# Stacks of the first head pair sent first, closing roots cut into units, GpSimd's closing operations in halves

## The diff under test

Three things change. The root of the closing layernorms is no longer one unit with the scaling: variance, seed and three Newton steps are units of their own, each counted as 0.4 of a step in the layout; jobs are laid 14 steps apart instead of 12. The stack transfers of k and of the first q go out for heads 0 and 1 first and for heads 2 and 3 after, with semaphores of their own. GpSimd's closing operations on batches 0 to 6 work on two halves of 512 columns, one after the other, and signal after the second.

```diff
-        ..., "gain1": "pool", "scale1": "dve", "bias1": "pool",
+        ..., "gain1": "pool", "var1": "dve", "seed1": "dve",
+        "root1a": "dve", "root1b": "dve", "root1c": "dve", "scale1": "dve", "bias1": "pool",
...
-POST_AT = {n: q - sum(r in list(POST)[:q + 1] for r in POST_READER.values()) for q, n in enumerate(POST)}
+POST_PART = 0.4
+def post_times():
+    at, times = 0.0, {}
+    for n in POST:
+        times[n] = at
+        if n in POST_READER:
+            continue
+        at += POST_PART if n[:-1] in ("var", "seed") or n[:4] == "root" else 1.0
+    return times
+POST_AT = post_times()
...
-POST_LAG, POST_BEGIN = 12, 14
+POST_LAG, POST_BEGIN = 14, 14
...
-            for _ in range(3):
-                step(nc.vector.tensor_tensor(t, y, y, ALU.mult))
-                step(nc.vector.tensor_tensor(t, t, v, ALU.mult))
-                step(nc.vector.scalar_tensor_tensor(y, t, 1.5, y, ALU.add, ALU.mult))
+        def rsqrt(step, y, v, t, eps):
+            root_seed(step, y, v, t, eps)
+            for _ in range(3):
+                root_step(step, y, v, t)
...
                             if job == ("k", 1):
-                                stack(job, (ks, stacked[0]), (0, 0, 1))
+                                stack(job, (ks, stacked[0]), (0, 0, 1), range(2))
                             if job[0] == "q" and job[2] == 1:
...
-                                stack(job, (qs[e % 2], stacked[1 + e % 2]), (0, 1, 0))
+                                if e == 0:
+                                    stack(job, (qs[0], stacked[1]), (0, 1, 0), range(2))
+                                    stack(("k", 1), (ks, k_rest), (0, 0, 1), range(2, NH))
+                                    stack(job, (qs[0], q_rest), (0, 1, 0), range(2, NH))
+                                else:
+                                    stack(job, (qs[e % 2], stacked[1 + e % 2]), (0, 1, 0))
...
+                        if batch < B - 1:
+                            for part in range(2):
+                                post_part(stage, i, slice(part * HALF_N, (part + 1) * HALF_N), t0 + part * HT, HT, part == 1)
+                        else:
+                            post_part(stage, i, slice(0, n * P), t0, n, True)
...
                                 if p == 0:
-                                    pe.wait_ge(stacked[0], 16 * 12)
-                                pe.wait_ge(stacked[1 + e % 2], 16 * 12 * (e // 2 + 1))
+                                    pe.wait_ge(stacked[0], 16 * 6)
+                                    pe.wait_ge(stacked[1], 16 * 6)
+                                else:
+                                    pe.wait_ge(*stack_done(1 + e))
+                            if m == 0 and p == 1:
+                                pe.wait_ge(k_rest, 16 * 6)
+                                pe.wait_ge(q_rest, 16 * 6)
...
+                                if k == 0:
+                                    act.wait_ge(q_rest, 16 * 6)
...
-                        elif stage in ("scale1", "scale2"):
+                        elif stage in ("var1", "var2"):
                             post_after(dve, "square" + stage[-1], i)
                             post_step(nc.vector.tensor_reduce(var, heads(g), AX.X, ALU.add))
                             post_step(nc.vector.tensor_scalar(var, var, 1.0 / D, None, ALU.mult))
-                            rsqrt(post_step, root, var, tmp, EPS_FFN)
+                            return
+                        elif stage in ("seed1", "seed2"):
+                            root_seed(post_step, root, var, tmp, EPS_FFN)
+                            return
+                        elif stage[:4] == "root":
+                            root_step(post_step, root, var, tmp)
+                            return
+                        elif stage in ("scale1", "scale2"):
                             post_after(dve, "gain" + stage[-1], i)
                             ins = nc.vector.tensor_tensor(heads(c), heads(c), each_head(root), ALU.mult)
```

## The computation

```python
x = x + gnn(layernorm(x), adj)          # neighbours' maximum, one matmul
x = x + experts(layernorm(x))           # argmax routing, two matmuls
x = x + relations(layernorm(x), adj)    # attention over all pairs of rows
# last layer: causal attention of 4 heads (n) and 4 experts (e), d = 32
sx = einsum("bsh,ndh->bnsd", x, hl_w) + hl_b
q = einsum("bnsd,neod->bneso", sx, wq); k = einsum("bnsd,nod->bnso", sx, wk)
att = softmax(einsum("bnesd,bntd->bnest", q, k) * d ** 0.5 + causal)
mixed = gated sum over e of att @ v
hn = layernorm(mixed + resid) * ln_g + ln_b          # per head, 32 channels
hx = where(fx == 0, 0, relu(where(fx == 0, 0, fx @ fc1.T + b1)) @ fc2.T + b2)   # fx = hn
hx = layernorm(hx + fx) * fn_g + fn_b
out = x + hx * softmax(hx @ fgate.T)[..., None]
```

## Baseline

| what | value |
|---|---|
| time, median of 3 runs | 3726.77 us (3721.27 to 3733.8) |
| the profiled execution's own time | 3728.98 us |
| its span | 3727.2 us |
| mean granted TensorE clock | 0.871 |
| TensorE matmul busy | 2832.4 us (76%) |
| VectorE busy | 2432.9 us (65%) |
| ScalarE busy | 1503.6 us (40%) |
| GpSimd busy | 1061.1 us (28%) |

### Its profile

How to read it: one execution, slowest core, us unless ns; L and a number is a source line. 1 busy time by engine, 2 the same in 40 slices (tenths; PEclk the granted TensorE clock), 3 DMA queues, 4 the chain that set the end, 5 groups by cost and what they waited for, 6 DMA issues and landing times. The chain is left out here.

```text
span 3727.2 us, 46958 instructions
## 1 busy us (share of the span) xinstructions
PE 2832.4 (76%) x14465; PEld 1709.8 (46%) x14488; DVE 2432.9 (65%) x7295; ACT 1503.6 (40%) x2987; POOL 1061.1 (28%) x902
## 2 busy tenths in 40 slices
PE   0035579887989698878988698869888899778873
PEld 0023445554545445544555455545555555544542
DVE  5646577757576667757676757756775556467665
ACT  0412234542455244532454245524454255334441
POOL 5443232124122231213222322224222000134444
PEclk9977779997999799987999698978998899878886
DMA  5444343215231333225321414233321211221100
GB/s 124 83 77 83 77 79 71 57 13 111 44 90 29 89 55 75 52 45 97 60 58 23 100 42 102 29 88 57 76 53 32 57 46 41 50 54 51 51 18 23
DMA packets 175533, 229.04 MB, mean 61 GB/s; under 512 B 41100, under 2 KB 131770, under 8 KB 175226
## 3 DMA queue, kind: packets, MB, share of 16 engines
q1 hardware_dynamic: 139248, 172.58, 16.3%
q0 software_dynamic: 23168, 47.49, 12.6%
q10 hardware_dynamic: 12810, 5.38, 0.5%
HBM read 137.23 MB, written 25.17 MB: 44 GB/s over the span
## 5 line engine op out<-in xcount | busy, mean ns | idle before, releaser
L1363 ACT ACTIVATE probs<-pc 128x512 f32<-128x512 f32 (+3 forms) x1536 | 730.8, 491 | 1121.2 <-PE acc L1206 602.5
L918 POOL DMA_INDIRECT feats<-table,idx x684 | 682.5, 998 | 1584.0 <-DVE agg L1711 1115.7
L1150 PE MATMUL ring_m<-ks,qs 96*128 96x512 f32 (+3 forms) x1536 | 631.7, 445 | 219.2 <-DVE mrow L1772 79.6
L1190 PE MATMUL pc<-qs,ks 128*128 128x512 f32 (+3 forms) x1536 | 679.5, 451 | 58.5 <-ACT probs L1363 50.8
L1768 DVE CUSTOM_DVE_ANT_0 ring_m<-ring_m,mask_max 128x128 f32<-128x128 f32 (+3 forms) x1024 | 497.5, 498 | 326.5 <-PE ring_m L1150 300.6
L1206 PE MATMUL acc<-probs,values 128*64 128x512 f32 (+3 forms) x3072 | 633.7, 537 | 0.0
L1772 DVE TENSOR_REDUCE mrow<-ring_m 128x1 f32<-128x512 f32 x512 | 351.1, 686 | 274.1 <-PE ring_m L1150 249.4
L1150 PEld LDWEIGHTS ring_m<-ks,qs 96*128 96x128 f32 x1536 | 327.2, 220 | 314.5 <-DVE mrow L1768 115.6
L1190 PEld LDWEIGHTS pc<-qs,ks 128*128 128x128 f32 x1536 | 304.9, 199 | 283.2 <-ACT probs L1363 190.6
L1206 PEld LDWEIGHTS acc<-probs,values 128*64 128x64 f32 x3072 | 197.9, 144 | 275.7 <-issue 222.0
L988 POOL TENSOR_TENSOR outs<-outs,pad 128x1024 f32<-128x1024 f32 x32 | 70.8, 2214 | 658.0 <-DVE outs L1803 657.9
(11 more groups left out here) (305 smaller groups left out, 4497.3 us busy)
## 6 DMA issues: line engine op xcount, KB each, us to landing
adj<-in_adj SPq DMA_DIRECT2D x128, 512.0 KB, 4.7
qs<-parts_h SPq DMA_DIRECT2D x192, 128.0 KB
qs<-probs SPq DMA_DIRECT2D x96, 128.0 KB
qs<-parts_l SPq DMA_DIRECT2D x96, 128.0 KB
feats<-table,idx POOLq DMA_INDIRECT x684
x_d<-x SPq DMA_DIRECT2D x16, 512.0 KB, 3.9
ks<-parts_h SPq DMA_DIRECT2D x64, 128.0 KB, 2.4
x<-in_x SPq DMA_DIRECT2D x9, 512.0 KB, 4.9
```

What stands on the lines that cost most here:

```text
L918: nc.gpsimd.indirect_dma_start((feats_odd if odd else feats)[h][:, slot - h * HALF[0], :], None, table[0:TROWS, :] if opening else table[: ...
L1150: nc.tensor.matmul(dst[:, 0:w], qs[e % 2][0:96, n, cols(i)], ks[0:96, n, c * HALF_N:c * HALF_N + w], start=True, stop=True).then_inc(m_rea ...
L1190: last = nc.tensor.matmul(pc[k % 2][:, 0:w], ks[:, n, cols(j)], qs[p // 2 % 2][:, n, s0:s0 + w], start=True, stop=not own)
L1363: nc.scalar.activation(probs[k % PROBS][:, 0:w], pc[k % 2][:, 0:w], ACT.Exp, scale=SCALE).then_inc(pr_ready, 1)
```

## Timing with the edit

New time over old: 0.9978, so close to no change.

The changed kernel took 3713.49 us (median of 20 runs, 3706.06 to 3727.42) beside 3724.88 us for the kernel before (20 runs, 3709.4 to 3733.8). The ratio is 0.9978, 95% interval 0.9968 to 0.9987: 8 us by the ratio, 11 us by the medians, where 29 us were forecast. Its profiled execution took 3721.43 us, with a span of 3719.6 us at a mean granted TensorE clock of 0.87.

What follows compares the result with a forecast made beforehand. Most bodies were taken as bound by a lockstep of TensorE and VectorE passing score blocks through three banks. 3726.8 us less 16 at the heads and 13 in the last body gave 3698 us, range 3674 to 3718.

Steps and rivals of the forecast that it cites:

- The heads of the bodies: At the start of seven bodies, the first pair's earlier transfers save VectorE's wait: 2.3 us each, 16 us.
- The head of the last body: At the last body's start VectorE arrives 9 us sooner but waits 9 us longer for GpSimd's first closing sum: no gain.
- The closing steps: In the last body, the root cut into six units and GpSimd's halves gain 12 to 14 us over 14 blocks.
- the end behind the last body: After the last body, the order stays the same and nothing is gained.
- The named risk: Closing steps 2.0 slots apart instead of 2.33 make VectorE and TensorE wait: 70 at 0.5 us, 3740 us; slower 0.06.
- The halves: In the last body, halves shorten GpSimd's 2.34 us operation that holds VectorE up; counted within the 12 to 14 us.

Runs made afterwards that it cites:

- the shift: The kernel before with all closing steps of batches 0 to 6 moved two slots earlier, distances unchanged: 3762.34 us beside 3719.95 us, ratio 1.0116.

## Looking back

### Why the prediction was half right

**The main cause of the outcome.** The change consists of a gain of 22 us at the heads of the bodies and of a loss of about 14 us in the last body, and comes out 8 to 11 us faster. The gain is the stack transfers, which now go out for the first two heads first: alone they gave 3701.28 us beside 3723.72 us for the kernel before. The loss is the new layout of the closing steps with its cut roots: alone they gave 3737.65 us. GpSimd's closing operations in halves alone gave 3720.42 us, a difference within the noise. These three sum to -11 us, what was measured for the whole by the medians (each has an interval about 15 us wide).

**The heads of the bodies: right in the mechanism, too small in size.** The prediction took VectorE's wait before the first maximum, 2.29 us, and not TensorE's, 6.16 us, as what a middle body gains, because VectorE has more to do there: 16 us over seven bodies. It counted all seven by the last of them. In the kernel before, VectorE's waits there were 1.34, 3.72, 3.23, 3.71, 3.62, 3.67 and 2.29 us, 21.6 us together, and with the new order they are gone. The runs with the transfers alone gave 22 us, with an interval of 14 to 29 us, which holds 16 as well. That the same kernel's trace was 16.0 us shorter over these bodies is luck: traces of kernels with the same code there differ by 13 us.

**The head of the last body: right.** TensorE's wait of 13.56 us looked like the largest prize, and the prediction gave it nothing, since VectorE would wait for the first closing sum anyway. TensorE's wait fell by 7.8 us, VectorE's wait for the sum grew by 7.3 us, from 4.42 to 11.74 us, where the prediction had 9 us for both, and with the transfers alone the last body took 483.4 us instead of 484.0 us.

**The closing steps: wrong, and this is the step that failed.** The prediction said that the root cut into units and GpSimd's halves gain 13 us in the last body, and that the layout, 2.0 slots a step in place of 2.33, was a risk but no term of the sum. Moving the jobs from 12 to 14 steps apart, with not one instruction changed, cost 21 us (3744.68 us beside 3723.72 us). The roots as units in that layout cost 14 us, the halves gave 3 us within the noise, so the two together lost 11 us where 13 us were to be gained. The cutting did shorten single waits, TensorE's longest weight-load wait for VectorE's maxima from 6.5 to 4.5 us. But their total did not fall: 48.1 us before, 48.4 us after. The prediction had read one of the two groups of these waits, 26.3 us; that group grew to 37.8 us while the other fell from 21.8 to 10.6 us. It also said that the end behind the last body gains nothing and keeps its order. The part behind the last score matmul became 4.6 us longer, 82.0 us instead of 77.4 us, which is most of the 7 us that the last body lost in the trace; with the 14 steps alone it was 83.5 us.

**The named risk: right in direction, wrong in its mechanism.** It said that closer steps make engines wait for results not yet there, and put the end at 3740 us. Spacing alone does not explain the cost. Jobs 11 steps apart have wider spacing, 2.48 slots, and took 3751.79 us beside 3727.39 us. (The old 12 steps laid over fewer slots, at 2.07 slots a step, did cost the 20 us that spacing would explain.) Nor is it mainly the meeting of two jobs' root blocks: 13 steps, where none meet, took 3745.63 us beside 3719.95 us. What is shown to cost is where the closing steps fall against the attention's own slots. With all distances kept and everything moved two slots earlier the kernel took 3762.34 us beside 3719.95 us, 42 us more. All five other placements of the old, uncut steps that were run (11 steps with an added wait, 13 steps, 14 steps, 12 steps over fewer slots, and everything two slots earlier) lost 20 to 42 us: the old one is the best of six, and here a change of layout has to be expected to lose, whatever it is made for. That this is also what costs in the change's own layout is likely from the 14 steps alone, but no run put the cut roots into the old places.

**How the placement reaches the time.** Two ways show in the last body's attention. One is waiting in turn: with everything two slots earlier TensorE idled 109.8 us instead of 93.4 us, TensorE's waits for VectorE's maxima went from 39.4 to 63.2 us, and VectorE's for TensorE's score matmuls from 60.0 to 82.5 us. The other is the clock: TensorE's busy time went from 313.3 to 324.2 us for the same work, at a mean granted clock of 0.79 instead of 0.82, that is, with more of the stretch at 1.2 GHz and less at 2.4 GHz. With 13 steps the loss was almost all of the second kind: idle 95.9 us, busy 333.5 us. The Trainium skill says, in "TensorE: Matmul & The Clock Gate", Part 1, that the throttled state is the default and that activity releases it; the rows here bear that out only in part. The kernel with everything two slots earlier idled more and had the lower clock, but the kernel with 11 steps idled most, 118.1 us, at 0.82, and the one with 13 steps hardly more than the kernel before, at 0.79. No run separates the clock from the waits, and which pattern of work costs the clock is open.

**The halves.** The prediction expected them to help because a 128x4 operation of VectorE took 1.31 us beside a GpSimd operation of 2.34 us. The Trainium skill, "SBUF — State Buffer", section "SBUF: two separate sides", tells of a port pair that the two engines share under an exclusive lock; the rows agree with such a block. The 128x4 operation began at 3275.39 us and ended at 3276.70 us, and the GpSimd operation beside it ended at 3276.68 us:

```profile
3274.34 2.34 POOL L942 TENSOR_TENSOR adj<-adj,ln_g 128x1024 f32<-128x1024 f32 x1 [1.17 <-ACT feats L1236]
```

Over the whole kernel this VectorE operation has a median of 0.16 us and took up to 1.97 us; with the halves alone it took up to 1.22 us. So the halves do shorten the block. In the time no gain could be told from noise: ratio 0.9991, interval 0.9969 to 1.0013. Why so little of it arrives was not looked into.

**What stays open.** Which closing steps suffer in which slots was not found. Nor can the cutting be priced by itself: with the roots as units the kernel is 7 us faster than with the layout of 14 steps alone, and TensorE idled 94.0 us instead of 107.7 us in the last body's attention, which would fit a gain from the cutting, but its steps also fall into other slots, and placement alone moves the time by more than that. And of the 42 us of the kernel with everything two slots earlier, its one trace shows 27.

### What to carry to other kernels

Where several engines walk through a common list of slots, treat the place of side work as a tuned constant of its own: any edit that moves it, even one that only adds finer steps, is to be timed against the same edit with the places searched again, and its price is not readable from durations. For a wait at the head of a stage, follow every in-order engine to its next stop: the gain is the wait of the engine that has the most to do, read in every stage and not in one, and nothing where another load, queued behind the same transfers, stops it a few microseconds later. A part that loses can hide behind one that gains; here the transfers alone were the better kernel by some 12 us.

### What the runs showed of the hardware that was not expected

A change of two slots in the place of small side work went with a mean granted clock of TensorE of 0.79 instead of 0.82 over 430 us, and the same matmuls took 11 us longer; with jobs 13 steps apart it was 20 us. These are single traces, but over all runs the clock of the whole program was lower too: 0.863 to 0.867 with the shift, 0.869 to 0.873 before.

The clock also differs between runs of one and the same kernel, and the time with it: of 34 runs of the kernel before, the slowest (3742.59 us) had a mean granted clock of 0.866 and the fastest (3705.39 us) one of 0.876.

A VectorE operation on 128x4 numbers, 0.16 us by its median, took up to 1.97 us in the kernel in which GpSimd's operations last 2.3 us, and up to 1.22 us where these are cut into halves.
